# Two graph layers, 32 graphs: the normalised input in token order, reciprocals spread on GpSimd, epsilon added on VectorE, and a new order of the products

## What was changed

`HT` is written in token order, with ScalarE and VectorE undoing the halves as they copy from PSUM (VectorE in two instructions of 256 columns for one of 512), and the mask keeps its columns. GpSimd spreads the reciprocals (`spread_reciprocals`) where ScalarE did. Epsilon is added by one VectorE instruction after `bn_aggr`, where GpSimd had one ahead of each power. The stages are one step closer: the oldest task belongs to `at(-5)`, where it was `at(-6)`. The order of the tasks is new on all engines; on TensorE the first weighing stands between the last transposes of probabilities and the first scores, the second between the denominators' transposes and the second scores. The banks are shared out anew, and the waits for them (`bank_read`, left out here) with them. The list of TensorE's products is the same.

```diff
--- before.py
+++ after.py
...
-        HT = two("HT", [P, 2, 2, FC, TT, P // 2], F32R)
+        HT = two("HT", [P, 2, FC, N], F32R)
...
-        S_ps = [banks[:, i] for i in (0, 7, 2, 6, 3, 2, 0, 1)]
-        T_ps = [banks[:, 0:2:1], banks[:, 0:2:1], banks[:, 0:2:1], banks[:, 4:6:1]]
+        S_ps = [banks[:, i] for i in (4, 0, 2, 3, 6, 4, 5, 7)]
+        T_ps = [banks[:, 4:6:1], banks[:, 6:8:1], banks[:, 2:4:1], banks[:, 6:8:1]]
         Q_ps, K_ps, V_ps, O_ps, Y_ps, MJ_ps, MI_ps, A_ps = (
-            banks[:, i] for i in (5, 4, 7, 6, 3, 5, 4, 6))
+            banks[:, i] for i in (0, 1, 1, 1, 6, 0, 3, 4))
...
-        HT_ps, R_ps, GT_ps = (halves(i) for i in (2, 4, 2))
+        HT_ps, R_ps, GT_ps = (halves(i) for i in (2, 6, 4))
...
-        AHEAD, BEHIND = 3, 6
+        AHEAD, BEHIND = 1, 5
...
-            first = 11
+            first = 10
...
             def step(at):
+                run(load_x, at(+1))
                 run(load_residual, at(-1))
                 run(store, at(-5))
-                run(load_x, at(+3))
...
             def rsqrt_1(n, half, p):
                 pool.wait_ge(st1_ok, n + 1)
-                stand_alone(pool, pool_passed)
-                pool.tensor_scalar(ve1[p][:], mv1[p][:, :, 1], LN_EPS, None, ALU.add).then_inc(ve1_ok, 1)
-                pool.wait_ge(ve1_ok, n + 1)
                 pool.tensor_tensor(rs1[p][:], ve1[p][:], minus_half[:], ALU.pow).then_inc(rs1_ok, 1)
...
+            def spread_reciprocals(n, half, p):
+                pool.wait_ge(rd_ok, n + 1)
+
+                wait(pool, r_mm, n - 1)
+                stand_alone(pool, pool_passed)
+                pool.tensor_copy(RDX[p][:], RD[p][:].to_broadcast([P, TT, H, HD])).then_inc(rdx_ok, 1)
+
             def rsqrt_2(n, half, p):
                 pool.wait_ge(st2_ok, n + 1)
-                stand_alone(pool, pool_passed)
-                pool.tensor_scalar(ve2[p][:], mv2[p][:, :, 1], LN_EPS, None, ALU.add).then_inc(ve2_ok, 1)
-                pool.wait_ge(ve2_ok, n + 1)
                 pool.tensor_tensor(rs2[p][:], ve2[p][:], minus_half[:], ALU.pow).then_inc(rs2_ok, 1)
...
             def step(at):
-                run(norm_1, at(+0))
+                run(rsqrt_2, at(-5))
+                run(norm_2, at(-5))
+                run(rsqrt_1, at(-1))
+                run(spread_reciprocals, at(-4))
+                run(add_deg_bias, at(-5))
+                run(norm_1, at(-1))
                 run(attended_lo, at(-4))
-                run(add_deg_bias, at(-5))
-                run(rsqrt_2, at(-4))
-                run(norm_2, at(-4))
-                run(rsqrt_1, at(+1))
-                run(add_out_bias, at(-2))
+                run(add_out_bias, at(-3))
...
-                act.activation(lying(HT[p][:, 0]), HT_ps, ACT.Relu).then_inc(hthi_ok, 1)
+                act.activation(by_halves(HT[p][:, 0]), runs(HT_ps), ACT.Relu).then_inc(hthi_ok, 1)
...
-            def spread_reciprocals(n, half, p):
-                act.wait_ge(rd_ok, n + 1)
-
-                wait(act, r_mm, n - 1)
-                act.activation(RDX[p][:], RD[p][:].to_broadcast([P, TT, H, HD]), ACT.Copy).then_inc(rdx_ok, 1)
...
             def step(at):
-                run(exps, at(-5), 7)
-                run(exps, at(-4), 0)
+                run(k_hi, at(-3))
+                run(copy_probs, at(-4), 0)
+                run(input_hi, at(-2))
+                run(copy_probs, at(-4), 1)
                 run(q_hi, at(-3))
-                run(copy_probs, at(-5), 1)
-                run(exps, at(-4), 1)
-                run(spread_reciprocals, at(-5))
-                run(input_hi, at(-2))
-                run(copy_probs, at(-5), 2)
-                run(copy_probs, at(-5), 3)
-                run(hidden_hi, at(-6))
-                run(copy_probs, at(-4), 0)
-                run(copy_denominators, at(-5))
-                run(exps, at(-4), 2)
-                run(attended_hi, at(-5))
-                run(exps, at(-4), 3)
-                run(neighbours_hi, at(-6))
-                run(exps, at(-4), 4)
-                run(exps, at(-4), 5)
-                run(k_hi, at(-2))
                 run(exps, at(-4), 6)
+                run(exps, at(-4), 7)
+                run(hidden_hi, at(-5))
+                run(copy_probs, at(-4), 2)
+                run(copy_probs, at(-4), 3)
+                run(copy_denominators, at(-4))
+                run(exps, at(-3), 0)
+                run(attended_hi, at(-4))
+                run(exps, at(-3), 1)
+                run(exps, at(-3), 2)
+                run(neighbours_hi, at(-5))
+                run(exps, at(-3), 3)
+                run(exps, at(-3), 4)
+                run(exps, at(-3), 5)
...
+            def relu_lo_halves(dst, src, ok):
+                hi, lo = by_halves(dst[:, 0]), by_halves(dst[:, 1])
+                for g in range(2):
+                    last = dve.scalar_tensor_tensor(out=lo[:, g], in0=runs(src)[:, g], scalar=0.0, in1=hi[:, g].bitcast(F32),
+                                                    op0=ALU.max, op1=ALU.subtract)
+                last.then_inc(ok, 1)
...
-            def statistics(n, p, src, bn, mv, bn_sem, ok, free=None):
+            def statistics(n, p, src, bn, mv, ve, bn_sem, mv_sem, ok, free=None):
                 for t in range(TT):
                     last = dve.bn_stats(bn[p][:, t], src[p][:, t])
                 last.then_inc(bn_sem, 1)
                 stand_alone(dve, dve_passed)
                 for t in range(TT):
                     last = dve.bn_aggr(mv[p][:, t], bn[p][:, t])
-                last.then_inc(ok, 1)
+                last.then_inc(mv_sem, 1)
+                dve.wait_ge(mv_sem, n + 1)
+                dve.tensor_scalar(ve[p][:], mv[p][:, :, 1], LN_EPS, None, ALU.add).then_inc(ok, 1)
...
-                relu_lo(HT[p], HT_ps, ht_ok, lying)
+                relu_lo_halves(HT[p], HT_ps, ht_ok)
...
             def step(at):
-                run(normalise, at(-5))
-                run(row_minima, at(-4), 4)
-                run(row_minima, at(-4), 5)
-                run(row_minima, at(-4), 6)
-                run(row_minima, at(-4), 7)
-                run(neighbours_lo, at(-6))
+                run(q_lo, at(-3))
+                run(copy_v, at(-3))
+                run(denominators, at(-4))
+                run(hidden_lo, at(-5))
                 run(row_minima, at(-3), 0)
                 run(row_minima, at(-3), 1)
+                run(normalise, at(-4))
                 run(row_minima, at(-3), 2)
+                run(row_minima, at(-3), 3)
+                run(row_minima, at(-3), 4)
+                run(row_minima, at(-3), 5)
+                run(row_minima, at(-3), 6)
+                run(neighbours_lo, at(-5))
+                run(row_minima, at(-3), 7)
+                run(add_own, at(-5))
+                run(add_input, at(-4))
+                run(statistics_2, at(-4))
+                run(statistics_1, at(+0))
                 run(k_lo, at(-2))
-                run(add_input, at(-5))
-                run(statistics_2, at(-5))
-                run(row_minima, at(-3), 3)
-                run(q_lo, at(-2))
-                run(add_own, at(-6))
-                run(denominators, at(-4))
-                run(add_aggregate, at(-6))
                 run(input_lo, at(-1))
-                run(copy_v, at(-3))
-                run(hidden_lo, at(-5))
-                run(statistics_1, at(+1))
+                run(add_aggregate, at(-5))
...
-                        last = pe.matmul(dst[c], w[:, u, k, P * c:P * c + P], src[:, v, :, k].rearrange("p g t i -> p g (t i)"),
+                        last = pe.matmul(dst[c], w[:, u, k, P * c:P * c + P], src[:, v, k],
...
-                by_token(V_ps, halved(HT[p]), wv, v_mm)
+                bank_read(n, ((klo_ok, 0),), ((of_ok, -2), (v_ok, -1)))
+                by_token(V_ps, plain(HT[p]), wv, v_mm)
...
                 pe.wait_ge(pt_ok, H // 2 * n + 2 * (c + 1))
                 if c == 0:
-                    pe.wait_ge(v_ok, n + 1)
-                    bank_read(n, ((out_ok, -2),), ((min_ok, 1, 3, 8), (of_ok, -1)))
+                    bank_read(n, ((v_ok, 1),), ((klo_ok, 1), (of_ok, -1)))
...
             def step(at):
-                run(turn_probs, at(-5), 2)
-                run(turn_probs, at(-5), 3)
-                run(weigh, at(-5), 0)
-                run(turn_hidden, at(-6))
-                run(turn_probs, at(-4), 0)
-                run(turn_denominators, at(-5))
-                run(weigh, at(-5), 1)
-                run(scores, at(-4), 1)
-                run(neighbours, at(-6))
+                run(project_v, at(-3))
+                run(turn_hidden, at(-5))
+                run(turn_probs, at(-4), 2)
+                run(turn_probs, at(-4), 3)
+                run(weigh, at(-4), 0)
+                run(scores, at(-3), 0)
+                run(turn_denominators, at(-4))
+                run(weigh, at(-4), 1)
+                run(scores, at(-3), 1)
+                run(neighbours, at(-5))
```

(66 more changed lines are left out.)

## The program it belongs to

```python
def _L0_gnn_ref(h, adj, Wq, bq, Wk, bk, Wv, bv, Wo, bo):
    q = split_heads(h @ Wq.T + bq)
    k = split_heads(h @ Wk.T + bk)
    v = split_heads(h @ Wv.T + bv)
    scores = jnp.einsum('bhqd,bhkd->bhqk', q, k) * scale
    scores = jnp.where(mask, -jnp.inf, scores)
    attn = jax.nn.softmax(scores, axis=-1)
    out = jnp.einsum('bhqk,bhkd->bhqd', attn, v)
    out = out.transpose(0, 2, 1, 3).reshape(b, n, D_MODEL)
    return out @ Wo.T + bo

def _L1_gnn_ref(x, adj, W, b):
    mi = jnp.einsum('bkd,od->bko', x, Wi)
    mj = jnp.einsum('bkd,od->bko', x, Wj)
    deg = a.sum(axis=1)
    return deg[None, :, None] * (mi + b) + jnp.einsum('ij,bjo->bio', a, mj)

h = jnp.maximum(_layernorm(x, axis=-1), 0.0)
x = x + _L0_gnn_ref(h, adj, ...)
h = jnp.maximum(_layernorm(x, axis=-1), 0.0)
x = x + _L1_gnn_ref(h, adj, W, b)
```

## The kernel as it stood

| | before |
|---|---|
| median of 3 runs | 595.18 us |
| profiled execution | 593.39 us, span 591.5 us |
| PE (TensorE products) busy | 562.3 us, 95% |
| PEld (its weight loads) busy | 493.7 us, 83% |
| ACT (ScalarE) busy | 524.9 us, 89% |
| DVE (VectorE) busy | 478.4 us, 81% |
| POOL (GpSimd) busy | 339.2 us, 57% |
| granted TensorE clock, mean | 0.991 |
| chain that ended last | PE 85%, DVE 6%, issue 4%, POOL 2%, ACT 1% |
| idle of PE between 300 and 547 us | 2.0 us of 247 |

### One profiled run, no edit

One profiled execution on the slowest core, in us unless ns is written; L12 is line 12 of the kernel. 1 busy time (PEld: TensorE's weight loads), 2 busy tenths in 40 slices (PEclk: granted clock), 3 DMA queues, 4 the chain that ended last, 5 costly groups with the idle time before them and its releaser, 6 DMA issues.

```text
span 591.5 us, 22899 instructions
## 1 busy us (share of the span) xinstructions
PE 562.3 (95%) x7984; PEld 493.7 (83%) x7984; DVE 478.4 (81%) x1775; ACT 524.9 (89%) x1479; POOL 339.2 (57%) x357
## 2 busy tenths in 40 slices
PE   7678999999999999999999999999999999999974
PEld 7567888888998888889888888988888899887864
DVE  5777888888898888889888888988888889887752
ACT  2599999999999999999999999999999999999940
POOL 6533656766555676555567756555775655544442
PEclk9899999999999999999999999999999999999997
DMA  6201101111110111111101111110111111001101
GB/s 226 90 2 38 38 12 47 56 56 54 57 56 19 34 53 53 53 53 53 33 20 53 53 53 53 53 37 16 53 53 54 57 55 38 26 14 39 55 19 36
DMA packets 28693, 28.44 MB, mean 48 GB/s; under 512 B 1760, under 2 KB 28512, under 8 KB 28640
## 3 DMA queue, kind: packets, MB, share of 16 engines
q1 hardware_dynamic: 28640, 27.73, 15.1%
HBM read 19.34 MB, written 8.39 MB: 47 GB/s over the span
## 4 chain that ended last, share of the span: by engine, by line
PE 85%; DVE 6%; issue 4%; POOL 2%; ACT 1%; POOLq 0%; DVEq 0%; ACTq 0%
PE banks L591 31%; PE banks L584 14%; PE banks L682 10%; PE banks L661 9%; PE banks L694 9%; PE banks L606 5%; PE banks L738 5%; DVE PR L405 2%; PE banks L575 1%; POOL XN L264 1%; DVE bn L422 1%; POOL rs L256 0%; ACT PT L316 0%; DVE X L512 0%; POOL OT L248 0%
## 5 line engine op out<-in xcount | busy, mean ns | idle before, releaser
L307 ACT ACTIVATE PR<-PR,MN 128x256 f32<-128x256 f32 x512 | 254.4, 505 | 1.2 <-DVE MN L405 1.1
L405 DVE CUSTOM_DVE_ANT_0 PR<-banks,mask 128x256 f32<-128x256 f32 x512 | 183.9, 420 | 16.0 <-PE banks L661 14.9
L316 ACT ACTIVATE PT<-banks 128x1024 f32<-128x1024 f32 x128 | 127.6, 1025 | 1.2 <-PE banks L682 1.0
L254 POOL TENSOR_SCALAR ve<-mv 128x2 f32<-128x2 f32 x32 | 7.3, 229 | 166.5 <-DVE mv L429 166.5
L307 ACT ACTIVATION_READ_ACCUMULATOR PR<-PR,MN 128x1 f32 x512 | 101.2, 198 | 0.0
L682 PE MATMUL banks<-idn,PR 64*128 64x64 f32 x2048 | 81.8, 224 | 2.2 <-issue 2.0
L264 POOL TENSOR_SCALAR XN<-X,mv,rs 128x256 f32<-128x256 f32 x64 | 78.2, 1232 | 8.0 <-POOL rs L256 8.0
L235 POOL TENSOR_SCALAR XN<-X,mv,rs 128x256 f32<-128x256 f32 x64 | 79.8, 1258 | 0.7 <-POOL rs L227 0.7
L682 PEld LDWEIGHTS banks<-idn,PR 64*128 64x128 f32 x2048 | 71.7, 139 | 7.7 <-issue 3.2
L661 PEld LDWEIGHTS banks<-K,Q 32*128 32x128 f32 x1536 | 50.5, 184 | 23.9 <-ACT PT L316 8.7
L661 PE MATMUL banks<-K,Q 32*128 32x256 f32 x1536 | 62.9, 293 | 6.1 <-DVE MN L405 5.0
(11 more groups left out here) (65 smaller groups left out, 1031.1 us busy)
## 6 DMA issues: line engine op xcount, KB each, us to landing
X<-in_x SPq DMA_DIRECT2D x32, 256.0 KB, 3.5
XB<-in_x SPq DMA_DIRECT2D x32, 256.0 KB, 2.8
out<-other_raw SPq DMA_DIRECT2D x32, 256.0 KB, 2.9
other_raw<-in_other_weights SPq DMA_DIRECT2D x1, 1024.0 KB, 7.3
qk_raw<-in_qk_weights SPq DMA_DIRECT2D x1, 512.0 KB, 3.7
adj_both<-in_adjacency SPq DMA_DIRECT2D x1, 512.0 KB, 4.4
rows<-in_bias_rows SPq DMA_DIRECT2D x1, 384.0 KB, 8.0
idn<-in_ident SPq DMA_DIRECT2D x1, 64.0 KB, 3.5
```

Of the source, the lines that this page charges most:

```text
L307: last = act.activation(PR[p][:, h, t], PR[p][:, h, t], ACT.Exp, scale=-1.0, bias=MN[p][:, h, t:t + 1], accum_out=DEN[p][:, h, t:t + 1])
L316: act.activation(PT[p][:, u], T_ps[u].rearrange("p g h n -> p g (h n)"), ACT.Copy).then_inc(pt_ok, 1)
L405: last = dve.tensor_tensor_reduce(out=PR[p][:, h, t], in0=S_ps[h][:, t], in1=mask[:, t], scale=1.0, scalar=3e38, op0=ALU.add, op1=ALU.min, ...
```

## Forecast, written ahead of the run

The prediction took TensorE to bound the kernel. From 595 us it subtracted 4 us for one gap less per step and 5 us for the shorter pipeline, giving 586 us, with 8 chances in 10 for 575 to 598 us.

## Timing with the edit

New time over old: 1.0089, so slower.

The changed kernel takes 600.50 us (median of 4 runs, 599.09 to 600.74) where the kernel before takes 595.21 us: 1.0089 times as long, with an interval of 1.0068 to 1.0111. It was measured again in a later session: 598.82 us beside 593.97 us, a ratio of 1.0096 (1.0078 to 1.0115). So the change costs about 5 us.

The account below looks back on a forecast made before the run.

Parts of the forecast that it names:

- TensorE bounds the kernel, at 16.97 us a step: Steady stage: TensorE sets the pace, 16.97 us between probability transposes, 543 us for 32 steps; filling and draining take another 48 us.
- The moved work costs nothing in the steady stage, since no engine is busy for a whole step: Steady stage: ScalarE, GpSimd and VectorE stay at some 16, 12 and 15 us of a 17 us step; moved work worth nothing.
- GpSimd spreads in 1.28 us: Spreading of reciprocals: GpSimd gains about 1.28 us per graph, where ScalarE loses 0.63 us.
- One run of full-height products less saves 0.13 us per step, 4 us in all: TensorE's steps: full-height products in two runs instead of three, one 0.13 us gap less, about 4 us over 32 steps.
- The shorter pipeline gives 4 to 6 us back in the ends: Filling and draining: the pipeline is one step shorter, and partly empty draining steps return 4 to 6 us of idle.
- I see no wait that must grow: Whole kernel: no wait need lengthen, as the weighings fill the time in which GpSimd spreads and ScalarE copies.
- The way to the other side: stages closer together, TensorE stalls 0.5 us a step, 602 us: Steady rival: one step's tasks wait on each other, 16 us over 32 steps, 9 back; slower by over 0.3% had chance 0.16.

## Review

### Why the prediction was wrong

I forecast 586 us (575 to 598) and faster; the kernel took 600.5 us and was slower. The main cause is that the change makes TensorE wait in two places: in the last but one step of the pipeline, by the new order, and in the slower of the two steps in the loop, for VectorE. With the hidden transposes of one graph put behind the next graph's first weighing in that one step, the kernel took 1.0017 times the kernel before, in place of 1.0096; with VectorE writing K's low part before the first statistics, and nothing else moved, 1.0054; with both, 0.9974 (0.9955 to 0.9994).

- **TensorE bounds the kernel, at 16.97 us a step.** TensorE was the bound, but one step was measured and it was the shorter of two. In the loop they alternate, 16.97 and 17.36 us. In the longer one TensorE already waited for VectorE's row minima (some 0.2 us each time), so VectorE's time was not free there.
- **The moved work costs nothing in the steady stage, since no engine is busy for a whole step.** This step failed. VectorE is busy 81% of the time, but its work from the first scores to K's low part is a chain that TensorE waits for once per pass of the loop (two steps): V shares a bank with K, and the first scores come after V. A pass took 34.54 us for 34.33 us before, and with K's low part earlier it was 34.3 us again. The moved work alone, in the old order, also made the pass 34.54 us, though the whole kernel took only 1.0013 times as long (0.9995 to 1.0030). So part of this cost is the moved work's own. How it divides between that work and the order is open, since no run has the new order without the moved work. One moved instruction is seen in it: the epsilon of the first statistics, new on VectorE, took 0.38 us in the slower step and 0.17 to 0.20 us in the other.
- **GpSimd spreads in 1.28 us.** It took 0.61 us. The row used was of another operation, a sum of two tensors; the size was off, and nothing hung on it.
- **One run of full-height products less saves 0.13 us per step, 4 us in all.** This step failed: the saving is there and is given back. In a step without stalls the seven dense products took 9.98 us before (from the start of each to the next task, aggregate to aggregate in the step from 517.85 us) and 9.86 us after (V to V from 86.09 us): 0.12 us less. But all the other tasks took 17.02 - 9.98 = 7.04 us and 17.07 - 9.86 = 7.21 us. In both orders a gap of 0.41 us or more stands in the weight loads behind each of the two weighings, so nothing is saved there. In the step from 86.09 us the first of them is 0.50 us, since the scores now follow there. TensorEngine Tiling (Array Packing) in the Trainium skill, Key Properties, says that a change of the tiling mode drains TensorE; that agrees with the gaps of 0.13 us (dense to 64-row transposes) and 0.41 us (weighing to scores) in these traces. What counts is each pair of neighbours, not the number of dense runs.
- **The shorter pipeline gives 4 to 6 us back in the ends.** This step failed, and is the larger part of the loss: start and drain together cost 3.1 us more. The first aggregate does start 4.7 us earlier (68.09 us for 72.75 us), but with less work done ahead of it; by V of graph 6 the lead is 2.3 us. The drain, from the last V product to the last aggregate, took 41.99 us for 37.58 us, and the step before it 16.75 us for 15.21 us. The chain from an output projection to the next hidden transposes is 7.6 to 8.1 us in both kernels. The old order had the next graph's probabilities and weighing there to fill it, the new order has them behind it: 2.85 us of stall, and two slow tasks after it, at a granted clock of 0.50. With these transposes moved in one step the drain was 39.3 us.
- **"I see no wait that must grow."** This failed in both places named above, and those waits are the loss.
- **The way to the other side: stages closer together, TensorE stalls 0.5 us a step, 602 us.** The time was near by luck. The steady steps lost about 0.1 us each, not 0.5 us, for VectorE and not for the spreading or the exponentials, and neither the 4 us of the gaps nor the 5 us of the ends, which it counted as saved, came back.

What stays open: moving the transposes of one step took 4.7 us off by the medians, and 2.7 us of it shows in the drain of its trace. The rest lies in the start, where the granted clock between 15 and 30 us was 0.89 in that trace, and 0.62 in one trace of the changed kernel and 0.83 in another, with the same instructions. Between two traces with equal starts, both with K's low part written early, the same move shortened the drain by 3.9 us. So its worth in the drain is between 2.7 and 3.9 us by these traces. Open too is why VectorE is slower in the first step of each pass.

### What to carry to other kernels

In a software pipeline, follow the rings: from a product to the engine that reads it, through that engine's fixed order to what holds a bank of TensorE, and back. An engine busy 81% of the time can lie in such a ring without a gap. Look at two steps of a loop, not one, and price the drain by the order that is left when the young graphs' tasks are gone: a task that waits for a long chain should have work ahead of it that doesn't.

### What was not expected of the hardware

- A stall of TensorE costs twice. With VectorE's sum that the input transposes wait for put later, TensorE stalled 2.1 us in each step, and behind the stall the granted clock was 0.56 in one stretch of 2.0 us and 0.62 in the next of 2.2 us, that is at its lower level (1.2 GHz) for most of them, and 1.00 (2.4 GHz) in the busy 11.8 us that followed. A step grew from 17.3 us to 20.8 us, but to 19.4 us in those steps in which the clock stayed at 1.00. So 2.1 us are the stall and 1.4 us the clock; the kernel took 689 us. TensorE: Matmul & The Clock Gate in the Trainium skill, Part 1, names these two levels and ties them to how busy the engine has been; the trace agrees, for in the steady steps of the other kernels, without such a stall, the granted clock stayed at 1.00.
- GpSimd copies 128x512 fp32 values, spread from 128x16, in 0.61 us, as fast as ScalarE (0.63 us) and half as long as its sum of two tensors (1.28 us).
- The same VectorE instruction, epsilon added to 128x2 values, took 0.38 us in the first step of each pass of the loop and 0.17 to 0.20 us in the second, behind the same instructions. The cause is open.
- The start is not the same from run to run: the first aggregate began at 68.09 and 68.44 us in two traces of the changed kernel, and at 65.04 us in a trace of the kernel with the one step of the drain reordered, whose start is the same.
